# Non-local attention on 2 x 64 x 96 x 96: scores taken from x as loaded, rstd folded into y, y made once per half of the partitions and copied across

## The chip, the cores and the metric

One core of one Trainium2 chip. The metric is the device time in microseconds (us). The engines are PE (TensorE: matmuls, with their weight loads listed apart as PEld), DVE (VectorE), ACT (ScalarE), POOL (GpSimd) and SP (SyncE, here only a queue that issues DMAs).

## What is computed

```python
x, theta, phi, W: B=2, C=64, N=96*96=9216 pixels
f = group_norm(x)                 # 32 groups of 2 channels, over all pixels; (x - mean) * rstd
xt = theta(f)                     # [B, N, C]
y  = phi(f)                       # [B, C, N]
scores = einsum('bnc,bcm->bnm', xt, y)
attn = softmax(scores, axis=1)    # over n, for each m
z = einsum('bnm,bmc->bnc', attn, xt)
out = x + W(z)
```

Everything is float32. The two products with the 9216 x 9216 matrix (the scores, and attn with xt) are nearly all of the work. The 1x1 convolutions are folded into small matrices: the kernel needs only y = A f + y_b against f, and v = f WX + v_bias.

## The kernel before, in words

**Tiling.** m is cut into groups of 384 (3 blocks b of 128 partitions), 24 groups for each batch entry, 48 turns t in all. n is cut into 9 chunks j of 1024, each held as two halves of 512: channels of the first half on partitions 0 to 63, of the second on 64 to 127. So `g` (128 x 9 x 512) holds a whole normalised batch entry, and every matmul is a 64x64 one, of which four can be in the array at once: row half r (partitions 0 to 63 or 64 to 127 of the operands) and column half (which partitions of PSUM it writes).

**One step of PE** (j of turn t) is `scores` for three blocks (4 matmuls of 512 columns each, two for each row half, into a slot of a ring of three PSUM slots of 1024 columns) and then `second_products`, 12 matmuls of probs with v_scaled for chunks that are 10 and 11 steps older. A float32 matmul shows as two matmul records, so a step is 24 records of L273 and 24 of L282. `second_products` puts its row half 0 on one chunk and its row half 1 on the chunk before.

**What hangs on a slot.** DVE takes the negated row maximum of a slot (L475), ACT makes exp of it into `probs` (L395), and then the slot is free for the next scores. At the end of a turn DVE joins the maxima and, after the first maximum of the next turn, the sums (`join_sums`, which ends in `factor`, L500); POOL then makes `v_scaled` of that turn in three pieces (L583), which the second products need from j = 1 of the next turn.

**y and v.** At j = 5 (`PREPARE`) of turn t, between the second and the third block of the second products, PE makes y and v of group t + 1 in a ring slot (`make_yv`): x_group holds the group's 384 pixels, normalised by POOL (L561), on both halves of the partitions. v is 6 matmuls of 64 columns on row half 0 (L326), y is 2 of 384 columns on row half 1 (L329), one for each half of PSUM's partitions, so that y stands on both. DVE adds the biases and takes both out (L450, L456), which frees the slot.

**Batch entry 1.** Its statistics are taken in turn 22 (`SWAP - 1`) from a staging tile. In turn 23 (`SWAP`) POOL normalises chunk j of it from the staging tile into g once the scores of that chunk are through (L594, L595). `acc`, which starts as x and takes up the z of all 24 groups, is stored when turn 23's z is added, and loaded again with x of the other entry (`reload`).

Of the kernel before, what the change touches and what calls it, by code (L numbers as in the profile page):

```python
# [8 lines left out]
ALU = mybir.AluOpType  # L9
# [4 lines left out]
P = 128  # L14
HALF = 512
CHUNK = 2 * HALF
G = 3
# [4 lines left out]
UP_LAG = LOW_LAG + 1  # L22
ADD_LAG = UP_LAG + 1
# [5 lines left out]
def attention_kernel(nc, x, wide_weights, narrow_weights, out):  # L29
# [8 lines left out]

    B, C, N = x.shape
# [4 lines left out]
    GM = G * P  # L44
    SWAP = GROUPS - 1
# [5 lines left out]
    with ExitStack() as ctx:  # L51
# [55 lines left out]
        acc_loaded = [sem(f"acc_loaded{j}") for j in range(NCH)]  # L107
# [13 lines left out]
        g0_ready = sem("g0_ready")  # L121
        g_ready = sem("g_ready")
        group0_ready = sem("group0_ready")
        group_ready = sem("group_ready")
        y_full = sem("y_full")
        v_full = sem("v_full")
        yv_read = sem("yv_read")
        scores_made = sem("scores_made")
# [54 lines left out]
        def _(sp):  # L183
            for k in range(NCH // LOAD):
                js = slice(k * LOAD, (k + 1) * LOAD)
                sp.dma_start(acc[0:C, js, :], x_halves[0, 0, :, js, :]).then_inc(x0_loaded[k], 16)  # L186
# [8 lines left out]
            load_group(0, 1, 1)  # L195

# [12 lines left out]
            def reload(c):  # L209
                j = c % NCH  # L210
                sp.wait_ge(out_stored[j], 32)
                for h in range(2):
                    sp.dma_start(acc[h * C:(h + 1) * C, j, :], x_halves[1, h, :, j, :]).then_inc(acc_loaded[j], 16)

            def turn(t):
                if t + 2 < TG:
                    sp.wait_ge(v_full, t + 1)
                    sp.wait_ge(y_full, t + 1)
                    load_group((t + 2) // GROUPS, t + 2, t % 2)
                if t == SWAP - 1:  # L220
                    for n in range(NCH + 1):
# [3 lines left out]
                if t == SWAP:  # L225
                    for n in range(NCH + 1, 2 * NCH):
                        sp.wait_ge(g_ready, n - 1)
                        load_stage(n)
                for j in range(NCH):
                    if GROUPS <= t < GROUPS + 2:  # L230
# [3 lines left out]
                        if c >= 1 and (c - 1) // NCH == SWAP:  # L234
                            reload(c - 1)
# [8 lines left out]
        def _(pe):  # L244
# [11 lines left out]
            def scores(t, k):  # L256
# [3 lines left out]
                if b == 0:  # L260
                    if t % GROUPS == 0:
                        if t == 0 and j == 0:
                            pe.wait_ge(g0_ready, 1)
                        else:
                            pe.wait_ge(g_ready, (NCH if t else 0) + j)
# [361 lines left out]
```

## Time and profile before

| | |
|---|---|
| time, median of 3 runs | 2314.55 us (2314.15 to 2315.26) |
| the profiled execution's own time | 2315.22 us |
| its span, first to last instruction | 2313.4 us |
| PE busy | 2278.1 us, 98% |
| DVE busy | 1914.0 us, 83% |
| ACT busy | 1485.5 us, 64% |
| POOL busy | 275.2 us, 12% |
| mean granted TensorE clock | 0.998 |

The span is the stretch that the trace covers; 1.8 us of the execution's time lie around it. A share near 100% names the engine whose work sets the length over most of the span; where it waits, it waits for one of the others, and those places are few. PE's busy time says nothing on how many of its four 64x64 tiles are at work.

### The profile page before, as it was taken

The numbers are of one execution on the slowest core, as the hardware profiler recorded it, in microseconds if no ns is written. First come the engines' busy times: TensorE is split into PE (matmuls) and PEld (weight loads), VectorE is DVE, ScalarE is ACT, GpSimd is POOL, SyncE is SP. The second block draws the span as 40 slices with busy tenths as digits, with TensorE's granted clock in tenths as the row PEclk, the third lists the DMA queues.
The fourth block names the chain that finished last, engine by engine and source line by source line (L and its number), as shares of the span: only waits on it lengthen the run. The fifth ranks groups of instructions, "written<-read, shape, count | busy, mean of one in ns | idle before, by whom it ended". The sixth has DMA issues, their size and how long they took to land.

```text
span 2313.4 us, 49420 instructions
## 1 busy us (share of the span) xinstructions
PE 2278.1 (98%) x21520; PEld 1268.4 (55%) x21520; DVE 1914.0 (83%) x2166; ACT 1485.5 (64%) x2642; POOL 275.2 (12%) x214
## 2 busy tenths in 40 slices
PE   5999999999999999999999999999999999999999
PEld 1355555555555555555445555555555555555554
DVE  7888888888888888889878888888888888888884
ACT  5666666666666666666656666666666666666662
POOL 3100011000100010001410001000100011000100
PEclk9999999999999999999999999999999999999999
DMA  2000000000000000001130000000000000000001
GB/s 58 5 5 5 8 5 5 5 8 5 5 5 9 5 5 5 5 13 46 41 86 5 8 5 5 5 8 5 5 5 5 8 5 5 5 8 5 1 1 42
DMA packets 16426, 26.95 MB, mean 12 GB/s; under 512 B 3105, under 2 KB 9265, under 8 KB 16209
## 3 DMA queue, kind: packets, MB, share of 16 engines
q1 hardware_dynamic: 15504, 22.43, 3.7%
q8 instruction: 169, 2.77, 0.5%
q10 hardware_dynamic: 624, 1.18, 0.2%
q14 instruction: 49, 0.39, 0.1%
q0 software_dynamic: 80, 0.18, 0.0%
HBM read 19.06 MB, written 4.72 MB: 10 GB/s over the span
## 4 chain that ended last, share of the span: by engine, by line
PE 93%; issue 3%; DVE 1%; POOL 1%; DMA 0%; ACT 0%; SPq 0%; POOLq 0%
PE ring L273 46%; PE zbank L282 45%; PE ring L282 1%; POOL g L561 1%; DVE neg_max L475 1%; PE ring L326 1%; DMA acc<-x 0%; ACT probs L395 0%; PE ring L329 0%; POOL v_scaled L583 0%; DVE bn L515 0%; SPq L186 0%; PE ring L335 0%; DVE acc L467 0%; DVE y L438 0%
## 5 line engine op out<-in xcount | busy, mean ns | idle before, releaser
L395 ACT ACTIVATE probs<-ring,neg_max 128x1024 f32<-128x1024 f32 x1296 | 1433.5, 1111 | 790.1 <-DVE neg_max L475 790.1
L475 DVE TENSOR_REDUCE neg_max<-ring 128x1 f32<-128x1024 f32 x1296 | 1510.2, 1218 | 75.7 <-PE ring L273 74.7
L273 PE MATMUL ring<-g,y 64*64 64x512 f32 x10368 | 1342.1, 591 | 6.8 <-ACT probs L395 5.0
L282 PE MATMUL zbank<-probs,v_scaled 64*64 64x512 f32 x10128 | 1329.1, 590 | 5.6 <-POOL v_scaled L583 5.6
L273 PEld LDWEIGHTS ring<-g,y 64*64 64x64 f32 x10368 | 621.6, 133 | 528.6 <-issue 264.9
L282 PEld LDWEIGHTS zbank<-probs,v_scaled 64*64 64x64 f32 x10128 | 632.1, 133 | 457.7 <-issue 259.3
L470 DVE TENSOR_TENSOR acc<-zbank,acc 128x512 f32<-128x512 f32 x413 | 285.5, 691 | 245.2 <-PE zbank L282 242.9
L583 POOL TENSOR_TENSOR v_scaled<-v,factor 128x192 f32<-128x192 f32 x144 | 161.8, 1151 | 1953.9 <-DVE factor L500 1953.9
L395 ACT ACTIVATION_READ_ACCUMULATOR probs<-ring,neg_max 128x1 f32 x1296 | 252.3, 195 | 0.0
L561 POOL TENSOR_SCALAR x_group<-x_group,mean,rstd 128x384 f32<-128x384 f32 x47 | 77.3, 1645 | 6.7 <-DVE rstd L443 6.7
L450 DVE TENSOR_SCALAR y<-ring,made_weights 128x384 f32<-128x384 f32 x48 | 29.7, 618 | 28.3 <-PE ring L329 28.2
L329 PE MATMUL ring<-x_group,made_weights 64*64 64x384 f32 x192 | 39.7, 491 | 0.0
L282 PE MATMUL ring<-probs,v_scaled 64*64 64x512 f32 x240 | 31.4, 597 | 0.5
L326 PEld LDWEIGHTS ring<-made_weights,x_group 64*64 64x64 f32 x576 | 24.8, 136 | 12.3 <-issue 4.1
L326 PE MATMUL ring<-made_weights,x_group 64*64 64x64 f32 x576 | 25.1, 220 | 3.2 <-DVE x_group L505 3.1
L467 DVE SCALAR_TENSOR_TENSOR acc<-ring,wide_sb,acc 128x512 f32<-128x512 f32 x9 | 6.8, 752 | 19.0 <-PE ring L282 19.0
L561 POOL TENSOR_SCALAR g<-stage,mean,rstd 128x512 f32<-128x512 f32 x9 | 18.7, 2073 | 27.8 <-DMA stage<-x 27.8
L282 PEld LDWEIGHTS ring<-probs,v_scaled 64*64 64x64 f32 x240 | 9.5, 132 | 21.0 <-issue 11.8
L561 POOL TENSOR_SCALAR g<-acc,mean,rstd 128x512 f32<-128x512 f32 x8 | 16.7, 2088 | 18.1 <-DVE rstd L443 18.1
L456 DVE TENSOR_TENSOR v<-ring,made_weights 128x192 f32<-128x192 f32 x48 | 16.7, 347 | 0.0
L329 PEld LDWEIGHTS ring<-x_group,made_weights 64*64 64x64 f32 x192 | 13.1, 134 | 3.6 <-issue 0.5
L515 DVE BATCH_NORM_STATS2 bn<-acc 128x6 f32<-128x512 f32 x9 | 5.6, 682 | 9.0 <-DMA acc<-x 8.8
(47 smaller groups left out, 97.1 us busy)
## 6 DMA issues: line engine op xcount, KB each, us to landing
x_group<-x SPq DMA_DIRECT2D x96, 96.0 KB, 2.5
stage<-x SPq DMA_DIRECT2D x36, 128.0 KB, 2.7
out<-acc SPq DMA_DIRECT2D x36, 128.0 KB, 2.3
acc<-x SPq DMA_DIRECT2D x18, 128.0 KB, 2.7
acc<-x SPq DMA_DIRECT2D x3, 384.0 KB, 10.0
acc<-x ACTq DMA_DIRECT2D x3, 384.0 KB, 8.6
v_scaled<-narrow_weights POOLq DMA_DIRECT2D x1, 112.2 KB, 6.6
wide_sb<-wide_weights POOLq DMA_DIRECT2D x1, 64.5 KB, 8.6
```

What stands on the lines that cost most here:

```text
L273: last = nc.tensor.matmul(ring[half * C:(half + 1) * C, place_in, r * HALF:(r + 1) * HALF], y[rows, t % 2, b, half * C:(half + 1) * C], g[ ...
L282: last = nc.tensor.matmul(z_place(c)[h * C:(h + 1) * C, :], v_scaled[rows, group % 2, j, b, :], probs[rows, c % SLOTS, b, h * HALF:(h + 1) ...
L326: last_v = nc.tensor.matmul(ring[half * C:(half + 1) * C, place_in, b * C:(b + 1) * C], lower[:, m0:m0 + C], WX_T[0:C, :], start=True, sto ...
L329: last_y = nc.tensor.matmul(ring[half * C:(half + 1) * C, place_in, HALF:HALF + GM], A_T[C:P, :], upper, start=True, stop=True)
L395: nc.scalar.activation(probs[:, (NCH * t + j) % SLOTS, b, :], ring[:, slot("scores", t, k), :], ACT.Exp, bias=neg_max[:, t % 2, k:k + 1], ...
L450: nc.vector.tensor_scalar(y[:, parity, :, :].rearrange("p b m -> p (b m)"), ring[:, held_in, HALF:HALF + GM], y_b, None, ALU.add).then_inc ...
L456: nc.vector.tensor_tensor(v[:, parity, :, :], ring[:, held_in, 0:G * C].rearrange("p (b c) -> p b c", b=G), v_bias.unsqueeze(1).to_broadca ...
L467: ins = nc.vector.scalar_tensor_tensor(acc[:, at, :], z_place(c), W_b, acc[:, at, :], ALU.add, ALU.add)
L470: ins = nc.vector.tensor_tensor(acc[:, at, :], z_place(c), acc[:, at, :], ALU.add)
L475: nc.vector.tensor_reduce(neg_max[:, t % 2, k:k + 1], ring[:, slot("scores", t, k), :], AX.X, ALU.max, negate=True).then_inc(max_taken, 1)
L561: return nc.gpsimd.tensor_scalar(dst, src, mean[:, batch:batch + 1], rstd[:, batch:batch + 1], ALU.subtract, ALU.mult)
L583: nc.gpsimd.tensor_tensor(v_scaled[:, parity, j0:j1, :, :], v[:, parity, :, :].unsqueeze(1).to_broadcast([P, j1 - j0, G, C]), factor[:, j0 ...
```

## The change

The mean's part of a score, y[m] times mean times rstd, is the same for all n, and a softmax over n drops it. So scores are taken from x as it was loaded, in `raw` (where g was), and rstd is multiplied into y when DVE takes it out. g is never made: DVE's first chunk and POOL's 8 others at the start are gone, and so are POOL's 9 in turn 23. In turn 23 SP loads x of batch entry 1 right into raw, chunk by chunk, once the scores have read the old one (`load_raw`). acc is no longer loaded: the first group of each batch entry adds z to raw instead (`add_z`), and there waits until acc was stored. The staging tile serves the statistics alone.

y of a group is made once: each half of the partitions gets the 192 columns ("own") that it holds first, in two matmuls of 96 columns, one on each row half, so in four tiles in all. v's three blocks go to row half 0 (blocks 0 and 1) and 1 (block 2). DVE takes out 192 columns for y instead of 384. The other 192 columns of each half come from the other half by a DMA (`copy_y`, two for each group, 48 KB each), which SP issues when y is taken out, and the first scores of the group wait for both. Group 0 is made whole (`make_first_yv`).

```diff
+V_AT, V_STEP, Y_AT = 192, 192, 256
+    OWN = GM // 2
-        g = sb("g", [P, NCH, HALF])
+        raw = sb("raw", [P, NCH, HALF])
-        y = sb("y", [P, 2, G, P])
+        y = sb("y", [P, 2, GM])
...
+            def copy_y(t):
+                parity = t % 2
+                sp.wait_ge(yv_read, 2 * t + 1)
+                for h in range(2):
+                    own, other = slice(h * C, (h + 1) * C), slice((1 - h) * C, (2 - h) * C)
+                    sp.dma_start(y[other, parity, OWN:GM], y[own, parity, 0:OWN]).then_inc(y_copied[parity], 16)
...
-            def reload(c):
-                j = c % NCH
-                sp.wait_ge(out_stored[j], 32)
+            def load_raw(j):
+                sp.wait_ge(scores_made, UNITS * SWAP + G * j + G)
                 for h in range(2):
-                    sp.dma_start(acc[h * C:(h + 1) * C, j, :], x_halves[1, h, :, j, :]).then_inc(acc_loaded[j], 16)
+                    sp.dma_start(raw[h * C:(h + 1) * C, j, :], x_halves[1, h, :, j, :]).then_inc(raw_loaded[j], 16)
...
                 for j in range(NCH):
+                    if t == SWAP:
+                        load_raw(j)
+                    if j == PREPARE and t < TG - 1 and t != SWAP - 1:
+                        copy_y(t + 1)
...
                     if t and j == 0:
-                        pe.wait_ge(yv_read, 2 * t + 2)
+                        pe.wait_ge(yv_read, 2 * t + 1)
+                        pe.wait_ge(y_copied[t % 2], 32 * ((t + 1) // 2))
                 for r in range(2):
                     rows = slice(r * C, (r + 1) * C)
                     for half in range(2):
+                        m0 = (b * P + half * C + r * OWN) % GM
                         last = nc.tensor.matmul(
                             ring[half * C:(half + 1) * C, place_in, r * HALF:(r + 1) * HALF],
-                            y[rows, t % 2, b, half * C:(half + 1) * C], g[rows, j, :], start=True, stop=True)
+                            y[rows, t % 2, m0:m0 + C], raw[rows, j, :], start=True, stop=True)
...
+            def make_yv(t, place_in):
+                parity = t % 2
+                pe.wait_ge(group_ready, t)
+                for b in (0, 2, 1):
+                    r = b // 2
+                    rows = slice(r * C, (r + 1) * C)
+                    for half in range(2):
+                        m0 = b * P + half * C
+                        last = nc.tensor.matmul(
+                            ring[half * C:(half + 1) * C, place_in, V_AT + b * V_STEP:V_AT + b * V_STEP + C],
+                            x_group[rows, parity, m0:m0 + C], WX_T[rows, :], start=True, stop=True)
+                last_of_row = [None, None]
+                for half in range(2):
+                    for r in range(2):
+                        rows = slice(r * C, (r + 1) * C)
+                        m0 = half * OWN + r * OWN // 2
+                        at = r * HALF + Y_AT
+                        last_of_row[r] = nc.tensor.matmul(
+                            ring[half * C:(half + 1) * C, place_in, at:at + OWN // 2],
+                            A_T[rows, :], x_group[rows, parity, m0:m0 + OWN // 2], start=True, stop=True)
...
+                    nc.vector.tensor_scalar(y[:, parity, 0:OWN].rearrange("p (r n) -> p r n", r=2), y_made,
+                                            y_b, scale, ALU.add, ALU.mult).then_inc(yv_read, 1)
...
-                if group >= GROUPS:
-                    dve.wait_ge(acc_loaded[at], 32)
+                if group == GROUPS:
+                    dve.wait_ge(out_stored[at], 32)
+                if group % GROUPS == 0:
+                    ins = nc.vector.tensor_tensor(acc[:, at, :], z_place(c), raw[:, at, :], ALU.add)
...
             normalise(x_group[:, 0, :], x_group[:, 0, :], 0).then_inc(group0_ready, 1)
-            normalise(g[:, 0, :], acc[:, 0, :], 0).then_inc(g0_ready, 1)
...
-            pool.wait_ge(rstd_made, 1)
-            for j in range(1, NCH):
-                normalise(g[:, j, :], acc[:, j, :], 0).then_inc(g_ready, 1)
...
-                if t == SWAP:
-                    for j in range(NCH):
-                        n = NCH + j
-                        pool.wait_ge(stage_loaded, 32 * (n + 1))
-                        pool.wait_ge(scores_made, UNITS * SWAP + G * j + G)
-                        normalise(g[:, j, :], stage[:, :], 1).then_inc(g_ready, 1)
```

`make_first_yv` has v's six matmuls on row half 0 as before, but ahead of y's, and y as four matmuls of 192 columns on row half 1 instead of two of 384.

Three places in the order of the instructions. The first is PE's queue around `make_yv` of group 2, in the middle of the second products of j = 5 of turn 1 (made_weights holds the folded matrices). Before:

```order
L273 MATMUL ring<-g,y 64x512 x12
L282 MATMUL zbank<-probs,v_scaled 64x512 x8
L326 MATMUL ring<-made_weights,x_group 64x64
L329 MATMUL ring<-x_group,made_weights 64x384
L326 MATMUL ring<-made_weights,x_group 64x64
L329 MATMUL ring<-x_group,made_weights 64x384
L326 MATMUL ring<-made_weights,x_group 64x64 x4
L282 MATMUL zbank<-probs,v_scaled 64x512 x4
```

and of the change, at the same place:

```order
L283 MATMUL ring<-raw,y 64x512 x12
L292 MATMUL zbank<-probs,v_scaled 64x512 x8
L353 MATMUL ring<-made_weights,x_group 64x64 x6
L362 MATMUL ring<-x_group,made_weights 64x96 x4
L292 MATMUL zbank<-probs,v_scaled 64x512 x4
L283 MATMUL ring<-raw,y 64x512 x12
```

The block stands between the same second products; it has 10 matmuls instead of 8, v's all ahead of y's.

The second is POOL's queue around turn 23, from the x_group of group 24 to that of group 25. Before:

```order
L561 TENSOR_SCALAR x_group<-x_group,mean,rstd 128x384
L561 TENSOR_SCALAR g<-stage,mean,rstd 128x512 x9
L583 TENSOR_TENSOR v_scaled<-v,factor 128x192
L583 TENSOR_TENSOR v_scaled<-v,factor 128x384
L583 TENSOR_TENSOR v_scaled<-v,factor 128x1152
L561 TENSOR_SCALAR x_group<-x_group,mean,rstd 128x384
```

and of the change:

```order
L603 TENSOR_SCALAR x_group<-x_group,mean,rstd 128x384
L621 TENSOR_TENSOR v_scaled<-v,factor 128x192
L621 TENSOR_TENSOR v_scaled<-v,factor 128x384
L621 TENSOR_TENSOR v_scaled<-v,factor 128x1152
L603 TENSOR_SCALAR x_group<-x_group,mean,rstd 128x384
```

The nine instructions between x_group and v_scaled are gone, and turn 23 looks like every other turn.

The third is SP's queue from turn 22 on, in the change (stage feeds the statistics, L211; L224 is `load_raw`, L207 `copy_y`, L218 a store):

```order
L211 DMA stage<-x 64x512 x14
L207 DMA y<-y 64x192 x2
L211 DMA stage<-x 64x512 x4
L196 DMA x_group<-x 64x384 x2
L224 DMA raw<-x 64x512 x12
L207 DMA y<-y 64x192 x2
L224 DMA raw<-x 64x512 x6
L196 DMA x_group<-x 64x384 x2
L218 DMA out<-acc 64x512 x4
L207 DMA y<-y 64x192 x2
L218 DMA out<-acc 64x512 x8
```

Each copy of y stands behind the transfers of the steps before it, and ahead of those of the steps after it.

## Rows read from the trace of the kernel before

**Rows 1.** The page: span, and busy time of each engine.

```profile
span 2313.4 us, 49420 instructions
...
PE 2278.1 (98%) x21520; PEld 1268.4 (55%) x21520; DVE 1914.0 (83%) x2166; ACT 1485.5 (64%) x2642; POOL 275.2 (12%) x214
```

**Rows 2.** The waits, whole run: who waited for whom, us, times, longest.

```profile
PE zbank L282 <- POOL v_scaled L583: 5.6, 1, 5.6
```

**Rows 3.** The chain of work, 137 to 182 us: start, us, what.

```profile
137.93 2.58 PE ring L273 x24
...
179.13 2.58 PE ring L273 x24
```

**Rows 4.** The timeline of PE at group 3's block of y and v.

```profile
136.26 0.49 PE L329 MATMUL ring<-x_group,made_weights 64*64 64x384 f32 x2
136.32 0.46 PE L326 MATMUL ring<-made_weights,x_group 64*64 64x64 f32 x10
136.59 0.49 PE L329 MATMUL ring<-x_group,made_weights 64*64 64x384 f32 x2
...
136.67 1.27 PE L282 MATMUL zbank<-probs,v_scaled 64*64 64x512 f32 x8
```

**Rows 5.** The timeline of PE, first v matmul of groups 5 and 23.

```profile
230.04 0.40 PE L326 MATMUL ring<-made_weights,x_group 64*64 64x64 f32 x8
...
1075.95 0.40 PE L326 MATMUL ring<-made_weights,x_group 64*64 64x64 f32 x8
```

**Rows 6.** Windows, group 23 to 24 to 26: PE, PEld, DVE, ACT, POOL; clock.

```profile
1075.95:1124.71 48.76, 48.72 (x457) 20.17 (x453) 44.93 (x65) 31.09 (x56) 11.51 (x8) 1.00 0.16 43
1124.71:1227.21 102.50, 96.88 (x900) 51.95 (x896) 79.31 (x89) 61.63 (x111) 22.11 (x14) 0.97 0.25 64
```

**Rows 7.** The timeline of DVE, POOL and PE at the start of turn 24.

```profile
1144.54 0.19 DVE L500 TENSOR_TENSOR factor<-correction,inv_total 128x27 f32<-128x27 f32 x1
...
1152.58 2.07 POOL L561 TENSOR_SCALAR g<-stage,mean,rstd 128x512 f32<-128x512 f32 x1 [3.35 <-DMA stage<-x]
1154.62 3.37 POOL L583 TENSOR_TENSOR v_scaled<-v,factor 128x192 f32<-128x192 f32 x3
1155.18 5.39 PE L282 MATMUL zbank<-probs,v_scaled 64*64 64x512 f32 x24 [5.62 <-POOL v_scaled L583]
```

**Rows 8.** The timeline in an ordinary turn: POOL's v_scaled, then weight loads.

```profile
250.34 0.51 POOL L583 TENSOR_TENSOR v_scaled<-v,factor 128x192 f32<-128x192 f32 x1 [41.99 <-DVE factor L500]
...
253.81 0.40 PEld L273 LDWEIGHTS ring<-g,y 64*64 64x64 f32 x8 [0.46 <-ACT probs L395]
254.30 0.78 PEld L282 LDWEIGHTS zbank<-probs,v_scaled 64*64 64x64 f32 x8
```

**Rows 9.** The timeline of DVE and PE at the start.

```profile
21.01 0.91 DVE L505 TENSOR_SCALAR g<-acc,mean,rstd 128x512 f32<-128x512 f32 x1
...
21.25 0.90 PE L329 MATMUL ring<-x_group,made_weights 64*64 64x384 f32 x1
...
21.94 0.86 PE L329 MATMUL ring<-x_group,made_weights 64*64 64x384 f32 x2
22.86 0.62 DVE L450 TENSOR_SCALAR y<-ring,made_weights 128x384 f32<-128x384 f32 x1 [0.93 <-PE ring L329]
...
23.89 5.65 PE L273 MATMUL ring<-g,y 64*64 64x512 f32 x32 [1.09 <-DVE v L456]
```

**Rows 10.** The timeline of PE after group 1's block, in turn 0.

```profile
48.52 3.08 PE L273 MATMUL ring<-g,y 64*64 64x512 f32 x24 [0.53 <-ACT probs L395]
```

**Rows 11.** The page's DMA issues: KB each, median us from issue to landing.

```profile
x_group<-x SPq DMA_DIRECT2D x96, 96.0 KB, 2.5
...
acc<-x SPq DMA_DIRECT2D x3, 384.0 KB, 10.0
```

**Rows 12.** The timeline of DVE at group 3's y and v.

```profile
137.14 0.62 DVE L450 TENSOR_SCALAR y<-ring,made_weights 128x384 f32<-128x384 f32 x1 [0.52 <-PE ring L329]
137.68 0.35 DVE L456 TENSOR_TENSOR v<-ring,made_weights 128x192 f32<-128x192 f32 x1
```

More of the change, by code:

```diff
@@ L106, in attention_kernel @@
         stage_loaded = sem("stage_loaded")
-        acc_loaded = [sem(f"acc_loaded{j}") for j in range(NCH)]
+        raw_loaded = [sem(f"raw_loaded{j}") for j in range(NCH)]
         out_stored = [sem(f"out_stored{j}") for j in range(NCH)]
@@ L185, in _ @@
                 js = slice(k * LOAD, (k + 1) * LOAD)
[L186 removed]
+                sp.dma_start(raw[0:C, js, :], x_halves[0, 0, :, js, :]).then_inc(x0_loaded[k], 16)
             def load_group(batch, t, parity):
@@ L260, in scores @@
                 if b == 0:
[L261 to L265, printed above, removed]
+                    if t == GROUPS:
+                        pe.wait_ge(raw_loaded[j], 32)
                     if t == 0 and j == 0:
@@ L325, in make_yv @@
                         m0 = b * P + half * C
-                        last_v = nc.tensor.matmul(ring[half * C:(half + 1) * C, place_in, b * C:(b + 1) * C],
+                        last_v = nc.tensor.matmul(ring[half * C:(half + 1) * C, 0, b * C:(b + 1) * C],
                                                   lower[:, m0:m0 + C], WX_T[0:C, :], start=True, stop=True)
-                        if b == 0:
-                            last_y = nc.tensor.matmul(ring[half * C:(half + 1) * C, place_in, HALF:HALF + GM],
-                                                      A_T[C:P, :], upper, start=True, stop=True)
@@ L331, in make_yv @@
-                last_y.then_inc(y_full, 1)
-                last_v.then_inc(v_full, 1)
+                for half in range(2):
+                    for part in range(2):
+                        m0 = (half + part) % 2 * OWN
+                        at = HALF + part * OWN
+                        last_y = nc.tensor.matmul(ring[half * C:(half + 1) * C, 0, at:at + OWN],
+                                                  A_T[C:P, :], upper[:, m0:m0 + OWN], start=True, stop=True)
+                last_v.then_inc(row0_full, 1)
@@ new lines, in make_first_yv @@
+                last_y.then_inc(row1_full, 1)
+            def make_yv(t, place_in):
[10 more added lines that the diff above has]
+                last_of_row = [None, None]
+                for half in range(2):
+                    for r in range(2):
[5 more added lines that the diff above has]
+                            A_T[rows, :], x_group[rows, parity, m0:m0 + OWN // 2], start=True, stop=True)
+                last_of_row[0].then_inc(row0_full, 1)
+                last_of_row[1].then_inc(row1_full, 1)
@@ L381, in _ @@
                 js = slice(k * LOAD, (k + 1) * LOAD)
-                act.dma_start(acc[C:P, js, :], x_halves[0, 1, :, js, :]).then_inc(x0_loaded[k], 16)
+                act.dma_start(raw[C:P, js, :], x_halves[0, 1, :, js, :]).then_inc(x0_loaded[k], 16)
             act.wait_ge(table_ready, 1)
@@ L514, in _ @@
                 for j in range(k * LOAD, (k + 1) * LOAD):
-                    nc.vector.bn_stats(bn[:, j, :], acc[:, j, :]).then_inc(bn_taken, 1)
+                    nc.vector.bn_stats(bn[:, j, :], raw[:, j, :]).then_inc(bn_taken, 1)
             aggregate(0)
```

58 lines of the change are left out of this document (27 added, 31 removed).

## The prediction, as it was put on record

> **What bounds the kernel now.** I read the page first: PE is busy 2278.1 of 2313.4 us [rows 1]. So I looked for two things: what PE's own stream consists of, and where it stops. The chain of work is PE alone for long stretches. Eight steps start 179.13 - 137.93 = 41.20 us apart [rows 3], 5.150 us for a step, in which each of the four tiles runs 12 records of 512 columns: 0.429 us each, 0.84 ns a column. Nothing in the change touches that part.
>
> The rest of a turn is the block that makes y and v. Groups 5 and 23 start theirs 1075.95 - 230.04 = 845.91 us apart [rows 5]; over 18 turns that is 46.995 us each. Nine steps are 46.350, so the block costs 0.645 us. That is just what y's two records of 384 columns take on row half 1: 768 x 0.84 ns = 0.645. The timeline shows the tiles of the other row half done sooner. v's first record on row half 0 starts at 136.32 and the second products come back there at 136.67 [rows 4]: six records for each tile in 0.35 us, 58 ns a record (its 64 columns alone would be 54), while y's second pair only starts at 136.59. Row half 1 sets the length, row half 0 has 0.3 us to spare.
>
> PE stops for POOL's v_scaled once in the whole run [rows 2]. The last factor of turn 23 was there at 1144.54 + 0.19, but POOL's queue had two normalisations of g in front, the last from 1152.58 to 1154.65, waiting for the staging tile; v_scaled came after it and PE started at 1155.18, 5.62 us late [rows 7]. In an ordinary turn POOL starts v_scaled at 250.34 and the second products that need it load at 254.30 [rows 8], 4 us to spare. After the stop PE was slow too: its 24 records took 5.39 us for 2.58 [rows 7, 3], and the mean granted clock of that stretch is 0.97 where its neighbour has 1.00 [rows 6]: 0.03 x 102.5 us, or about 6 us at the lower of the two levels (1.2 for 2.4 GHz), after it had stood still. Together: groups 24 to 26 lie 102.50 us apart [rows 6] for 2 x 46.995 = 93.99, so this one place costs 8.5 us.
>
> **The block, new.** Row half 0 gets four short v records and two y records of 96 columns a tile: 4 x 58 ns + 2 x (96 x 0.84 = 81, and 2 more, half of what the short record shows above its columns) = 0.232 + 0.166 = 0.40 us. Row half 1 gets 2 x 58 + 166 = 0.28 us. The longer counts: 0.645 - 0.40 = 0.245 us saved a block. From both sides: with columns alone, 224 x 1.68 ns = 0.376, it saves 0.27; if the row halves took turns (10 pairs of records one after the other: 6 x 58 + 4 x 83 = 0.68 us), it would cost 0.035 more. I take 0.245, as the two row halves were seen side by side in rows 4, each at its own pace. It counts in groups 2 to 47: 46 blocks. Group 1's lies in turn 0, where the scores behind it wait for ACT to free a slot (48.52, 0.53 us idle) [rows 10]. 46 x 0.245 = **11.3 us less** (12.4 and -1.6 at the ends).
>
> The Trainium skill speaks against such small pieces: TensorEngine Tiling (Array Packing), section Performance Considerations, has some 60 cycles of overhead in each matmul and advises against splitting a dimension that is already small. Taken as 25 ns added to each of row half 0's six records, the block would be 0.376 + 0.15 = 0.526 us and the saving an estimated 5.5 us. By the row above a 64-column record costs 4 ns over its columns, so the sum goes by the row.
>
> **The switch of the batch entry.** POOL's nine instructions in turn 23 are gone and v_scaled follows the factor directly, as in rows 8. Nothing late takes its place: raw of chunk j is loaded a whole turn (47 us) ahead of its use, against 2.5 us for a transfer [rows 11]. **8.5 us less**; the bounds are 8.5 (all) and 0 (another wait at the same point).
>
> **The start.** DVE's g (0.91 us from 21.01) and POOL's eight run beside PE's first block, for which DVE then still waits 0.93 us [rows 9]: removing them gives nothing. But v now stands ahead of y in that block. Before, y's first record started at 21.25 and its second pair at 21.94, 0.69 apart, at the lower clock; y has the same columns now, on the same row half. At best it starts as before (0). If it starts only with v's last record it is 5 x 0.107 = 0.5 us late (64 columns at twice 0.84 ns), and if its two column halves then also wait for each other by two records of 192 columns (2 x 0.32), 1.2. In rows 4 y (136.26) started before v (136.32) though v stands first, so tiles take their records some way ahead, but not six: I take **0.3 us more**.
>
> **Costs at nothing.** DVE takes out 192 columns of y for 384 (0.62 us [rows 12]), hidden either way: its slot is needed again only by the third block of scores after it, over 1.5 us later. The wait on the copies: y is out by about 137.76 [rows 12], two DMAs land 2.5 us on (by the nearest, the x_group loads [rows 11]), at 140.3, and the scores that need them start three steps after the block, at 136.3 + 0.6 + 15.4 = 152: 12 us of cover. Behind the waiting copy in SP's queue stand only the next x_group load, not needed for a turn, and the loads of raw or the stores, a turn early too. The load of acc that went, and the new wait of `add_z` for a store nine steps old, are off PE's path. The matmuls of mean and variance in turn 23 (48.76 us for 46.995 [rows 6]) stay as they are.
>
> **Sum.** 2315.22 - 11.3 - 8.5 + 0.3 = 2295.7 for the profiled execution, which lay 0.67 above the median: **2295.0 us**.
>
> **Rivals.**
> - *The block does not get shorter (0.08).* The change would not do what it says: the four tiles' short records go one after another, 0.68 us. 2314.55 - 8.5 + 0.3 + 1.6 = 2308. For it: no row has short records on both row halves at once. Against it: rows 4. The Trainium skill, TensorE: Matmul & The Clock Gate, section Step-by-step: what each phase is for, has matmuls stay in program order, which would lead here too; the y records at 136.26 that overtook the v's at 136.32 speak against it.
> - *The saving runs into ACT (0.06).* In each turn, in the second step, weight loads wait 0.46 us for ACT (253.81) [rows 8], since DVE's `join_sums` has put off the maxima. PE does not stop for it: one row half is ahead and loses its lead there. If the lagging half has under 0.15 us to spare, a turn gets 0.1 shorter instead of 0.245: 46 x 0.1 = 4.6, and 2301.7.
> - *The switch keeps its stop (0.04).* Something else, a load of raw or DVE's wait for a store, ends last at turn 24: 2295.0 + 8.5 = 2303.5. Against it: both are a turn early.
> - *The copies come late (0.02), the slower side.* The first scores of 47 turns wait for the landing. From y's taking out to its use there are 14 us; the longest transfers of the trace take 10.0 (384 KB) [rows 11] against 2.5 for 96 KB. It decides from 14 us on, and to end slower than before the copies must land 0.42 us beyond that (19.5 / 47).
> - *More gain (0.02)*: columns alone in the block and no delay at the start, 2293.5 or less.
>
> **How the numbers follow.** My forecast has 0.78, with its own range of 2293 to 2298. To leave out no more than 2 in 10, the range goes from 2292.5 to 2304.0: it takes in the ACT case and the kept stop, and leaves out the block that stays long and the late copies. This kernel's runs differ by 0.05%; about 0.2% (4.6 us) is what a measurement can tell from none. All cases but the late copies end under 2309.9, the unshortened block only just: faster 0.95, same 0.03, slower 0.02.
>
> **What would show it.** Right: blocks of y and v 46.75 us apart in the chain of steps; second products back on row half 0 about 0.40 us after v's first record; no wait of PE for v_scaled, and a clock of 1.00 from group 24 to 26, 93.5 us apart; the first scores at 24.2. Wrong: PE waiting for a DMA of y at the head of a turn, intervals of 46.9 or more, or a wait for ACT on PE itself in the second step.

## The result, and the profile after

The changed kernel takes 2296.24 us (median of 6 runs, 2295.72 to 2296.52) against 2314.53 us (6 runs, 2313.94 to 2315.26): 18.3 us less, a ratio of 0.9921 with a 95% interval of 0.9911 to 0.9932. The forecast was 2295.0 us in a range of 2292.5 to 2304.0. The page of the changed kernel, span and busy time of each engine:

```profile
span 2294.4 us, 49640 instructions
PE 2264.7 (99%) x21712; PEld 1056.0 (46%) x21712; DVE 1908.3 (83%) x2165; ACT 1485.9 (65%) x2642; POOL 240.2 (10%) x197
```

PE is still the engine that sets the length [rows 1]; it is busy for 13.4 us less and idle for 5.6 us less (29.7 for 35.3). POOL lost 35.0 us, none of which counts by itself. Its block of y and v for group 3 now, in the timeline of PE:

```profile
136.94 0.40 PE L353 MATMUL ring<-made_weights,x_group 64*64 64x64 f32 x9
137.12 0.29 PE L362 MATMUL ring<-x_group,made_weights 64*64 64x96 f32 x1
...
137.24 0.33 PE L362 MATMUL ring<-x_group,made_weights 64*64 64x96 f32 x6
137.34 1.09 PE L292 MATMUL zbank<-probs,v_scaled 64*64 64x512 f32 x8
```

The second products come back at 137.34, 0.40 us after v's first record, where y's row half was busy for 0.645 us before (the prediction's working from [rows 4]). These two times are of row half 1, which goes first here (by the order of the records and by the signal that its last y record gives). Row half 0 is 0.06 us behind at both ends (137.00 and 137.40) and takes 0.40 us too, with its six records close together. Row half 1 has records for 0.28 us alone, but does not get ahead by it: its two v records would be over at 137.06, and its first y record starts at 137.12. The first v record of groups 4 and 23 in the same view:

```profile
183.69 0.34 PE L353 MATMUL ring<-made_weights,x_group 64*64 64x64 f32 x8
...
1071.91 0.34 PE L353 MATMUL ring<-made_weights,x_group 64*64 64x64 f32 x8
```

888.22 us for 19 turns is 46.748 us a turn, for 46.995 [rows 5]. The windows from group 23 to 24 and from 24 to 26 (busy time of PE, PEld, DVE, ACT, POOL; then the granted clock):

```profile
1071.91:1120.32 48.41, 48.37 (x461) 19.31 (x456) 44.63 (x65) 30.97 (x56) 5.02 (x4) 1.00 0.18 52
1120.32:1213.75 93.43, 93.43 (x908) 44.29 (x904) 79.20 (x89) 61.75 (x111) 10.01 (x8) 1.00 0.18 44
```

93.43 us instead of 102.50 [rows 6], PE busy for all of it, clock 1.00. The factor of turn 23 and what POOL does after it, in the timeline:

```profile
1139.92 0.19 DVE L543 TENSOR_TENSOR factor<-correction,inv_total 128x27 f32<-128x27 f32 x1
1140.19 3.37 POOL L621 TENSOR_TENSOR v_scaled<-v,factor 128x192 f32<-128x192 f32 x3 [36.33 <-DVE factor L543]
```

v_scaled starts at once; it lay 9.9 us behind the factor in [rows 7]. The start, in the timeline (DVE's x_group, PE's first block, DVE's y, PE's first scores):

```profile
20.32 0.48 DVE L548 TENSOR_SCALAR x_group<-x_group,mean,rstd 128x384 f32<-128x384 f32 x1
...
20.95 0.58 PE L332 MATMUL ring<-made_weights,x_group 64*64 64x64 f32 x6 [3.15 <-DVE x_group L548]
21.23 0.59 PE L338 MATMUL ring<-x_group,made_weights 64*64 64x192 f32 x2
...
21.60 1.18 PE L338 MATMUL ring<-x_group,made_weights 64*64 64x192 f32 x6
22.94 0.68 DVE L489 TENSOR_SCALAR y<-ring,made_weights,rstd 128x384 f32<-128x384 f32 x1 [2.14 <-PE ring L338]
23.94 6.46 PE L283 MATMUL ring<-raw,y 64*64 64x512 f32 x32 [1.16 <-DVE v L498]
```

and of the kernel before, DVE's x_group:

```profile
20.62 0.48 DVE L505 TENSOR_SCALAR x_group<-x_group,mean,rstd 128x384 f32<-128x384 f32 x1
```

Here y's first record starts 0.28 us after v's (20.95) where both started together (21.24 and 21.25), and the first scores 3.62 us after x_group, for 3.27 (20.62 to 23.89 [rows 9]). They start at 23.94, not at the 24.2 that the prediction named, because x_group itself came 0.30 us sooner in this execution. The first 32 score records take 6.46 us for 5.65 [rows 9]. One window of PE's, before and then after (busy time and records, granted clock), tells why:

```profile
28.00:29.00 1.00, 1.00 (x16) 1.00 0.00 0
28.00:29.00 1.00, 1.00 (x8) 1.00 0.00 0
```

The granted clock reads 1.00 in both, but this microsecond holds twice as many of the same records in the kernel before as in the change. So PE rose to its full rate later in the profiled execution of the change.

The two profiled spans differ by 19.0 us. Along the chain of blocks that is +0.6 up to group 1's block (47.75 for 47.11), 0.0 from there to group 4's (135.94 in both), -4.7 to group 23's, -0.3 to group 24's, -9.1 to group 26's, -5.2 to group 47's and -0.4 to the end.

### The profile page after: what moved, and what is told of

Same layout as the page of the kernel before. It is cut to its first block, busy times and chain, and to the rows that moved or that the text cites. A ratio compares the mean times of both kernels' runs of the same rounds, so it can differ in the third digit from the quotient of the medians.

```text
span 2294.4 us, 49640 instructions
## 1 busy us (share of the span) xinstructions
PE 2264.7 (99%) x21712; PEld 1056.0 (46%) x21712; DVE 1908.3 (83%) x2165; ACT 1485.9 (65%) x2642; POOL 240.2 (10%) x197
## 4 chain that ended last, share of the span: by engine, by line
PE 98%; DVE 1%; ACT 0%; DMA 0%; issue 0%; SPq 0%; DVEq 0%
PE ring L283 48%; PE zbank L292 47%; PE ring L292 1%; DVE neg_max L518 1%; ACT probs L429 0%; PE ring L362 0%; DMA raw<-x 0%; PE ring L353 0%; DVE bn L558 0%; PE ring L369 0%; PE ring L338 0%; PE ring L332 0%; SPq L191 0%; DVE acc L510 0%; DVE y L472 0%
## 5 line engine op out<-in xcount | busy, mean ns | idle before, releaser
L283 PE MATMUL ring<-raw,y 64*64 64x512 f32 x10368 | 1221.2, 591 | 7.1 <-ACT probs L429 5.3
L292 PE MATMUL zbank<-probs,v_scaled 64*64 64x512 f32 x10128 | 1199.6, 589 | 0.0
L283 PEld LDWEIGHTS ring<-raw,y 64*64 64x64 f32 x10368 | 513.8, 133 | 615.1 <-issue 554.3
L292 PEld LDWEIGHTS zbank<-probs,v_scaled 64*64 64x64 f32 x10128 | 504.7, 133 | 556.4 <-issue 556.2
L513 DVE TENSOR_TENSOR acc<-zbank,acc 128x512 f32<-128x512 f32 x395 | 273.1, 691 | 225.8 <-PE zbank L292 223.7
L494 DVE TENSOR_SCALAR y<-ring,made_weights,rstd 128x192 f32<-128x192 f32 x47 | 22.4, 477 | 22.1 <-PE ring L362 22.1
L353 PEld LDWEIGHTS ring<-made_weights,x_group 64*64 64x64 f32 x564 | 24.2, 134 | 21.9 <-issue 20.5
L508 DVE TENSOR_TENSOR acc<-zbank,raw 128x512 f32<-128x512 f32 x18 | 12.5, 692 | 10.5 <-PE zbank L292 10.4
L362 PE MATMUL ring<-x_group,made_weights 64*64 64x96 f32 x376 | 20.9, 256 | 0.0
L558 DVE BATCH_NORM_STATS2 bn<-raw 128x6 f32<-128x512 f32 x9 | 5.6, 682 | 8.8 <-DMA raw<-x 8.8
L510 DVE SCALAR_TENSOR_TENSOR acc<-zbank,wide_sb,acc 128x512 f32<-128x512 f32 x9 | 6.8, 751 | 5.2 <-PE zbank L292 5.2
```

Source lines behind the costliest of these rows:

```text
L283: last = nc.tensor.matmul(ring[half * C:(half + 1) * C, place_in, r * HALF:(r + 1) * HALF], y[rows, t % 2, m0:m0 + C], raw[rows, j, :], st ...
L292: last = nc.tensor.matmul(z_place(c)[h * C:(h + 1) * C, :], v_scaled[rows, group % 2, j, b, :], probs[rows, c % SLOTS, b, h * HALF:(h + 1) ...
L353: last = nc.tensor.matmul(ring[half * C:(half + 1) * C, place_in, V_AT + b * V_STEP:V_AT + b * V_STEP + C], x_group[rows, parity, m0:m0 + ...
L362: last_of_row[r] = nc.tensor.matmul(ring[half * C:(half + 1) * C, place_in, at:at + OWN // 2], A_T[rows, :], x_group[rows, parity, m0:m0 + ...
L494: nc.vector.tensor_scalar(y[:, parity, 0:OWN].rearrange("p (r n) -> p r n", r=2), y_made, y_b, scale, ALU.add, ALU.mult).then_inc(yv_read, 1)
L510: ins = nc.vector.scalar_tensor_tensor(acc[:, at, :], z_place(c), W_b, acc[:, at, :], ALU.add, ALU.add)
```

## The experiments

Each kernel ran beside the kernel before on the same chip; that one's median lay between 2314.17 and 2314.54 us in all of them. Edits are against the changed kernel where nothing else is said.

### Scores from raw alone

```diff
-                for b in (0, 2, 1):
-                    r = b // 2
...
+                lower, upper = x_group[0:C, parity, :], x_group[C:P, parity, :]
+                for b in range(G):
+                    for half in range(2):
+                        m0 = b * P + half * C
+                        last_v = nc.tensor.matmul(ring[half * C:(half + 1) * C, place_in, b * C:(b + 1) * C],
+                                                  lower[:, m0:m0 + C], WX_T[0:C, :], start=True, stop=True)
+                        if b == 0:
+                            last_y = nc.tensor.matmul(ring[half * C:(half + 1) * C, place_in, HALF:HALF + GM],
+                                                      A_T[C:P, :], upper, start=True, stop=True)
...
-                        copy_y(t + 1)
```

> The change without its block in four tiles: scores from raw with rstd in y, but y and v made as before (y whole, two matmuls of 384 columns on row half 1) and no copies. My theory (the gain is a block shorter by 0.247 us in each turn, plus the stop at turn 24): blocks stay 46.995 us apart, groups 24 to 26 lie 94.0 us apart instead of 102.5, no wait of PE for v_scaled; 8.5 us under the kernel before, about 2306.0 us. Rival (the switch's gain hangs on the shorter block or on the copies' order in SP's queue): a stop is left at turn 24, and the time is over 2308.

2306.95 us, ratio 0.9967 (0.9955 to 0.998), 7.5 us less than before. The first v record of groups 4 and 23 in PE's timeline:

```profile
183.31 0.34 PE L326 MATMUL ring<-made_weights,x_group 64*64 64x64 f32 x6
...
1076.21 0.34 PE L326 MATMUL ring<-made_weights,x_group 64*64 64x64 f32 x6
```

That is 46.995 us a turn, as before, and PE has no wait for v_scaled; groups 24 and 25 lie 46.80 us apart. So this half removes the stop without any help from the block, as my theory had it. The medians lie 7.5 us apart, the two profiled spans 8.4 (2305.0 and 2313.4).

### The block and the copies alone

The kernel before, with `make_yv`, `make_first_yv`, `copy_y` and the two steps of `take_yv` from the change; g stays, and with it the loads of the staging tile in turn 23, so in that turn the copies stand behind one of them in SP's queue.

```diff
-                            y[rows, t % 2, b, half * C:(half + 1) * C], g[rows, j, :], start=True, stop=True)
+                            y[rows, t % 2, m0:m0 + C], g[rows, j, :], start=True, stop=True)
```

> The kernel before with the new block and the copies of y alone; g is still normalised by POOL and DVE. My theory: blocks 46.75 us apart, the stop of 5.6 us for v_scaled and the low clock after it still there (24 to 26: 102.0 us), 44 to 46 blocks x 0.247 = 11 us less, 0.3 to 0.9 more at the start: about 2304.0 us. Rival (raw and block are not independent): intervals other than 46.75, or a sum of the two parts' gains that misses the 18.3 us of the change by over 2 us.

2304.86 us, ratio 0.9959 (0.9944 to 0.9973), 9.6 us less. Blocks are 46.748 us apart, and in the list of waits the stop is there, with a second one that nobody expected:

```profile
PE zbank L300 <- POOL v_scaled L630: 4.7, 1, 4.7
...
PE ring L291 <- DMA y<-y: 1.7, 1, 1.7
```

The stop for v_scaled is 4.7 us and not 5.6, but ahead of it, at the head of turn 24, PE waits 1.7 us for the copies of y. In this kernel SP issues them at 1136.65, 2.7 us before PE goes on with the scores at 1139.37, as they stand behind a load of the staging tile that waits for POOL. Together groups 24 to 26 lie 102.58 us apart here, for 102.50 [rows 6]. So the late-copies rival of the prediction came true in one turn of this kernel. In the change these loads are gone from turn 23, and the wait with them. The two halves' gains come to 7.5 + 9.6 = 17.1 us of the change's 18.3. The 1.2 us that are missing are within what this wait and the spread of these runs (2303.81 to 2306.16) can make.

### v on row half 0, the own columns of y on row half 1

```diff
-                for b in (0, 2, 1):
-                    r = b // 2
-                    rows = slice(r * C, (r + 1) * C)
+                for b in range(G):
                     for half in range(2):
...
+                        last_v = nc.tensor.matmul(ring[half * C:(half + 1) * C, place_in, b * C:(b + 1) * C],
+                                                  x_group[0:C, parity, m0:m0 + C], WX_T[0:C, :],
+                                                  start=True, stop=True)
+                        if b == 0:
+                            last_y = nc.tensor.matmul(
+                                ring[half * C:(half + 1) * C, place_in, HALF:HALF + OWN], A_T[C:P, :],
+                                x_group[C:P, parity, half * OWN:(half + 1) * OWN], start=True, stop=True)
```

> The change with all of v (three blocks, 6 records of 64 columns a tile) on row half 0 and the own 192 columns of y in one piece on row half 1 (2 records a tile). My theory (the block costs what its longer row half takes): row half 0 0.35 us, row half 1 0.32 us, so blocks 46.70 us apart instead of 46.748 and 2.1 us less than the change, about 2294.1 us. Rival (the block costs by its number of records or by its columns in sum): 16 records instead of 20 for the same columns; by records 0.395 x 16/20 = 0.32 and 46.67 us apart, by columns no change, 46.748.

2294.17 us, ratio 0.9912 (0.9897 to 0.9927), 2.1 us less than the change. PE's timeline at group 4's and group 23's block:

```profile
183.73 0.33 PE L355 MATMUL ring<-x_group,made_weights 64*64 64x192 f32 x2
...
1071.03 0.33 PE L355 MATMUL ring<-x_group,made_weights 64*64 64x192 f32 x2
```

887.30 / 19 = 46.700 us. With the nine steps (46.350) the block is 0.35 us, the six records of v on row half 0. Had the number of records counted it would have been 46.67, had the columns in sum, 46.748.

### The change's pieces, put on the wrong row half

```diff
-                for b in (0, 2, 1):
-                    r = b // 2
-                    rows = slice(r * C, (r + 1) * C)
+                for b in range(G):
+                    rows = slice(0, C)
```

> The change with v's third block moved to row half 0 as well, y still in four tiles: same records and columns as the change, only the balance differs. My theory (longer row half): row half 0 takes 6 x 58 + 2 x 81 ns = 0.51 us, blocks 46.86 us apart, 46 x 0.115 = 5.3 us more than the change, about 2301.6 us. Rival (records or columns in sum): 46.748 us apart and no change from 2296.2 us.

2301.25 us, ratio 0.9943 (0.9928 to 0.9958), 5.0 us more than the change. The first v record of groups 4 and 23:

```profile
183.70 0.34 PE L352 MATMUL ring<-made_weights,x_group 64*64 64x64 f32 x6
...
1074.13 0.34 PE L352 MATMUL ring<-made_weights,x_group 64*64 64x64 f32 x6
```

890.43 / 19 = 46.865 us a turn: a block of 0.515 us, 6 x 58 + 2 x 83 ns. The same 20 matmul records, the same columns, and only their split over the row halves differs. This and the run before decide it: the longer row half is what a block costs.

The shorter row half gains nothing by being short here. PE's timeline at group 3's block:

```profile
135.91 1.09 PE L292 MATMUL zbank<-probs,v_scaled 64*64 64x512 f32 x8
136.83 0.45 PE L352 MATMUL ring<-made_weights,x_group 64*64 64x64 f32 x9
137.07 0.29 PE L361 MATMUL ring<-x_group,made_weights 64*64 64x96 f32 x1
...
137.29 1.09 PE L292 MATMUL zbank<-probs,v_scaled 64*64 64x512 f32 x8
```

Row half 1 is through with its second products at 135.91 + 2 x 0.43 = 136.77, and its first y record starts only at 137.07, with the fifth of row half 0's six v records begun. In the run before, with y's matmuls between v's, y on row half 1 started at once, 0.43 us after the last second products there (183.73). What holds it when all of v stands ahead was not tested.

### POOL's nine instructions without the loads

```diff
+                if t == SWAP:
+                    for j in range(NCH):
+                        pool.wait_ge(scores_made, UNITS * SWAP + G * j + G)
+                        normalise(stage[:, :], stage[:, :], 1).then_inc(pool_step, 1)
+                        pool.wait_ge(pool_step, j + 1)
```

> The change with nine normalisations of 128x512 back in POOL's queue in turn 23, between x_group and v_scaled, each after the scores of its chunk as before, but worked in place on the staging tile, with no load between them (they are of no use to the output). Theory A (the stop at turn 24 came from the wait for the staging tile's loads, 3.4 us before each instruction, not from POOL's work): the ninth is over some 2 us after the last scores of turn 23, ahead of the factor, so no stop and 2296.2 us. Theory B (POOL's instructions themselves were the hold-up, as I told it in the prediction): a stop of several us for v_scaled, up to 2304.7 us.

2296.66 us, ratio 0.9922 (0.9907 to 0.9937), and no stop. In POOL's timeline v_scaled comes 0.14 us after the factor is there (1140.15 + 0.19), with all nine done, the first four of them one behind the other:

```profile
1104.07 8.59 POOL L604 TENSOR_SCALAR stage<-stage,mean,rstd 128x512 f32<-128x512 f32 x4
...
1140.48 3.37 POOL L622 TENSOR_TENSOR v_scaled<-v,factor 128x192 f32<-128x192 f32 x3 [3.33 <-issue]
```

Theory A holds: POOL's work was not the hold-up. In the kernel before each normalisation but the first stands behind 3.3 to 4.0 us of waiting for the staging tile (3.35 in [rows 7]), which could only be loaded again when the one before had been read. The first had begun late, at 1108.23, behind rstd, while the scores of its chunk were long through; and with load and work at 5.54 us a round (1108.23 to 1152.58 in eight) against PE's steps of 5.15, the nine could not catch up. Without the loads they do.

### POOL late by three instructions

```diff
+                    if t == GROUPS:
+                        for i in range(3):
+                            normalise(stage[:, :], stage[:, :], 1).then_inc(pool_step, 1)
+                            pool.wait_ge(pool_step, i + 1)
```

> The change with three normalisations of 2.07 us each put in front of v_scaled in turn 24 alone (they are of no use to the output): v_scaled comes 6.3 us later where it has about 4.1 to spare. Expected a stop of PE of about 2.2 us. If the clock falls only after a stop as long as that of before (5.6 us), the cost is 2.2 us and the granted clock stays at its upper level: 2298.4 us. If any stop of 2 us brings the lower level, there are 3 us more: 2301.3 us.

2300.07 us, ratio 0.9937 (0.9922 to 0.9952), 3.8 us more than the change. PE's timeline:

```profile
1141.75 2.80 PE L284 MATMUL ring<-raw,y 64*64 64x512 f32 x24
1146.90 4.50 PE L293 MATMUL zbank<-probs,v_scaled 64*64 64x512 f32 x24 [2.35 <-POOL v_scaled L626]
```

and the window around it:

```profile
1145.00:1155.00 10.00, 8.10 (x60) 2.81 (x64) 4.77 (x6) 4.00 (x9) 6.26 (x5) 0.83 0.00 0
```

The stop is 2.35 us, and the clock fell too: 0.83 over 10 us is 3.4 us at the lower level, and 24 records took 4.50 us for 2.80. So this stop costs 1.5 us or more on top of itself: 2.35 + 1.7 by the rows, 3.8 in all by the medians. The expectation of 3 us on top was too high for this one; before it was 2.9 on top of 5.6, 8.5 in all.

### The copies issued later

```diff
-                        if n == PREPARE + 1:
-                            copy_y(t + 1)
...
-                    if j == PREPARE and t < TG - 1 and t != SWAP - 1:
+                    if j == NCH - 1 and t < TG - 1:
+                        sp.wait_ge(scores_made, UNITS * t + UNITS)
                         copy_y(t + 1)
```

> The change with the copies of y issued only when the last scores of the turn are through, 15 us later than in the change: what is left before their use are the second products of the last step, 2.6 us, against 1.9 us to landing. Theory (12 us of cover, a landing in about 2 us): no wait of PE for a copy, 2296.2 us, or a few tenths a turn where the landing takes over 2.6. Rival (the copies are near their limit as it is): every turn waits, tens of us more.

2314.32 us, ratio 1.0 (0.9991 to 1.0009): 18.1 us more than the change, all of its gain. The timeline at the head of a turn:

```profile
247.94 2.83 PE L291 MATMUL zbank<-probs,v_scaled 64*64 64x512 f32 x24
248.27 1.12 SPq L207 DMA_DIRECT2D y<-y  x2
...
250.83 0.24 PEld L282 LDWEIGHTS ring<-raw,y 64*64 64x64 f32 x8 [0.94 <-ACT probs L428]
...
250.86 0.66 PE L282 MATMUL ring<-raw,y 64*64 64x512 f32 x4
```

SP sees the last scores at 248.27, 0.3 us after the second products began; it spends 1.12 us on issuing the two copies, and the weights of the next scores are loaded at 250.83, 2.56 us after the first issue, although a copy lands in 1.9. The second products end at 250.52 (247.94 + 2.58), so PE loses 0.34 us. The column of releasers names ACT for it, but the exps around it end at 250.1 and 251.2, not at the load. By the time it is the copy, and the chain of work at the head of turn 24 names it:

```profile
1144.64 0.54 SPq L207
...
1145.22 1.92 DMA y<-y
...
1147.28 2.76 PE ring L282 x21
```

One issue, 0.58 us with the gap behind it, then 1.92 to the landing of the second copy: 248.27 + 2.50 = 250.77, and the load follows at 250.83. Up to group 23 turns are 47.04 us apart, 0.29 more, and from group 26 on 47.09, 0.34 more. The first of them loses 2.3, as no second products stand in turn 0 to cover the copy, and turn 24 loses 1.6, as the copies stand behind the last loads of raw in SP's queue. My expectation took the landing for the whole cost; the second copy's issue comes in between. The stops of 0.3 us brought no low clock: no turn in the middle costs more than its stop.

### The copies with no cover

Against the run before:

```diff
+                        if t:
+                            sp.wait_ge(z_done, NCH * t - 1)
```

> As the run before, but the copies are issued when the second products of the turn's last step are through too, so that nothing covers them: the late-copies rival of the prediction made real. Expected a stop of PE at the head of each of 47 turns of 1.9 us for the landing and 0.1 to 0.3 for the semaphores, 47 x 2.1 = 99 us more than the change, about 2395 us, and more if the clock falls after such stops. If much less, PE hides part of a late copy by itself.

2502.98 us, ratio 1.0812 (1.0794 to 1.083): 206.7 us more than the change, twice what was expected. The list of waits:

```profile
PE ring L284 <- DMA y<-y: 125.1, 46, 3.1
```

and a window behind one of the stops:

```profile
113.00:118.00 5.00, 5.00 (x36) 1.90 (x32) 3.65 (x7) 1.98 (x3) 1.85 (x3) 0.66 0.11 33
```

PE stops 46 times for 2.7 us, not 2.1, and behind a stop the clock falls: the mean of 0.66 over 5 us is 0.34 x 5 = 1.7 us of work lost. Stops and clock come to 4.4 us, all of the 4.4 us that a turn is longer.

### The last version with the first block interleaved

Against the version with v on row half 0 and y on row half 1:

```diff
-                for half in range(2):
-                    for part in range(2):
-                        m0 = (half + part) % 2 * OWN
-                        at = HALF + part * OWN
-                        last_y = nc.tensor.matmul(ring[half * C:(half + 1) * C, 0, at:at + OWN],
-                                                  A_T[C:P, :], upper[:, m0:m0 + OWN], start=True, stop=True)
+                        if b < 2:
+                            at = HALF + b * OWN
+                            n0 = (half + b) % 2 * OWN
+                            last_y = nc.tensor.matmul(ring[half * C:(half + 1) * C, 0, at:at + OWN],
+                                                      A_T[C:P, :], upper[:, n0:n0 + OWN], start=True, stop=True)
```

> The version with v on row half 0 and the own columns of y on row half 1, and in the first block v's and y's matmuls again in turns, as in the kernel before, instead of v ahead of y. Blocks 46.70 us apart as without this edit. If v ahead of y is what the start lost, the first scores start 3.4 us after DVE's x_group instead of 3.6, 0.2 us less in all: 2293.9 us. Rival (the start's loss is DVE's longer instruction for y and the time at which the clock rises, neither of them touched): no change from 2294.2.

2293.66 us (2293.19 to 2293.99), ratio 0.9911 (0.9896 to 0.9926), the fastest here: 20.5 us under the kernel before of its session, 2.6 under the change. PE's and DVE's timeline at the start:

```profile
20.55 0.48 DVE L539 TENSOR_SCALAR x_group<-x_group,mean,rstd 128x384 f32<-128x384 f32 x1
...
23.90 1.13 PE L283 MATMUL ring<-raw,y 64*64 64x512 f32 x4 [1.17 <-DVE v L489]
```

The first scores start 3.35 us after x_group, where v ahead of y had 3.61 to 3.62. So v ahead of y cost 0.26 us. The median moved by 0.5 against its sister of another session, which the start alone does not explain and the spread of sessions may.

### join_sums longer by 0.4 us

```diff
+                for i in range(2):
+                    nc.vector.tensor_tensor(max_diff[:, :], chunk_sum[:, parity, :], correction[:, :], ALU.mult
+                                            ).then_inc(dve_step, 1)
+                    dve.wait_ge(dve_step, LINKS * t + 2 + i)
```

> The change with two more small DVE instructions of 0.18 us each in join_sums (their result is not used), 0.4 us between the first and the second maximum of each turn. It asks how near the ACT case of the prediction is. In the kernel before and in the change weight loads wait up to 0.48 us for ACT in the second step of a turn, and PE itself does not. If PE has under 0.4 us to spare there, a turn gets longer by what is missing: with 0.15 us to spare 47 x 0.25 = 12 us more, about 2308; if it has more than 0.4 to spare, 2296.2 us.

2309.19 us, ratio 0.9979 (0.997 to 0.9989), 13.0 us more. The first v record of groups 4 and 23, with the added pair in DVE's timeline:

```profile
184.73 0.34 PE L353 MATMUL ring<-made_weights,x_group 64*64 64x64 f32 x10
...
1078.05 0.34 PE L353 MATMUL ring<-made_weights,x_group 64*64 64x64 f32 x10
...
250.71 0.40 DVE L536 TENSOR_TENSOR max_diff<-chunk_sum,correction 128x27 f32<-128x27 f32 x2
```

893.32 / 19 = 47.017 us a turn, 0.27 more for 0.42 us added (two instructions and the gap behind each). It is lost where the prediction had put the ACT case, in the scores of the second step of a turn, which take 3.08 us where the change's take 2.80:

```profile
253.54 3.08 PE L283 MATMUL ring<-raw,y 64*64 64x512 f32 x24
```

PE had about 0.15 us to spare for ACT there. The ACT case of the prediction did not happen, but it was that near.

## Why the prediction was right, and where it was off

**The block.** Row half 0 was forecast at 0.40 us and 46.75 us a turn; measured 0.40 and 46.748. The rule behind it, that the longer row half is the price, held in four splits: 0.645, 0.515, 0.40 and 0.35 us. The rival of a block that stays long is dead. What did not come true is row half 1's 0.28 us: it takes 0.40 us too, in step with row half 0. That changes nothing in the price, which the longer one sets, and in the versions with y's matmuls between v's each row half did keep its own pace. The overhead for each matmul in the Trainium skill (TensorEngine Tiling (Array Packing), Performance Considerations), added to each record as the prediction's estimate had it, would have given 46.88. The page itself has a matmul of 1 column take as long as one of 60, so it speaks of a floor and not of an addition, and the 58 ns for 64 columns here, 4 over the columns alone, agree with that.

**Number of blocks.** I counted 46. From group 1's block to group 4's the two kernels take the same 135.94 us, so the blocks of groups 2 and 3 gave nothing: 0.5 us of the 1.2 by which the forecast missed. No wait took the gain. PE's timeline of the kernel before, at the blocks of groups 2, 4 and 5:

```profile
89.02 0.55 PE L329 MATMUL ring<-x_group,made_weights 64*64 64x384 f32 x2
...
89.62 0.28 PE L326 MATMUL ring<-made_weights,x_group 64*64 64x64 f32 x4
...
183.05 0.40 PE L326 MATMUL ring<-made_weights,x_group 64*64 64x64 f32 x8
183.26 0.49 PE L329 MATMUL ring<-x_group,made_weights 64*64 64x384 f32 x2
...
230.25 0.49 PE L329 MATMUL ring<-x_group,made_weights 64*64 64x384 f32 x2
```

Row half 1, with the longer list, begins group 2's block 0.60 us ahead of row half 0, group 3's 0.06 us ahead (136.26 and 136.32 [rows 4]), group 4's 0.21 us behind, and it stays 0.21 behind (230.25 and 230.04 [rows 5]). While it had a lead to use up, a turn took what row half 0 took: group 3's block comes 46.70 us after group 2's and group 4's 46.73 after that, not 46.995. The price of 0.645 us holds from group 4 on. The prediction put it on every block after the first, without a look at which row half led there.

**The switch.** Forecast 8.5 us, measured 9.07 - 2 x 0.247 = 8.6 in the profiles, and 7.5 in the medians for that half of the change alone. In the other kernel that has the stop it was 4.7 us with 1.7 of waiting for a copy ahead of it, and the interval about the same, 102.58. Whether the place costs less in other executions no trace shows. The size was right, the cause told imprecisely: I said POOL's nine instructions stood in front of v_scaled. They did, but with nothing to wait for they would have been through in time. The single staging tile's load and use in turns was the hold-up.

**The start.** Forecast 0.3 us more, measured 0.35, of which 0.26 are v ahead of y (shown by interleaving them). The rest, 0.08, stays in the interleaved version, where DVE's y takes 0.68 us for 0.62. A further 0.6 us in the profiled execution is PE's full rate, which came later. Not a consequence of the change: the run with three late POOL instructions has the change's start word for word, and its first 32 score records take 5.66 us, not 6.46.

```profile
24.15 5.66 PE L284 MATMUL ring<-raw,y 64*64 64x512 f32 x32 [1.16 <-DVE v L499]
```

**The copies.** In the change they are issued at 138.28, land by about 140.8 (0.58 + 1.92 later) and are needed at 153.65, so they have 13 us of cover. The forecast said 12: its 152 us for the first scores left out the third block of the second products (0.86 us) behind the block, and its 14 us from y's taking out to its use is low by as much. The late versions bear out that nothing is lost until the cover is used up. What lies past it costs its own length where the stop is 0.3 us and more than that where it is 2.7, since the clock falls then.

**What is open.** The medians moved by 18.3 us where the profiled spans moved by 19.0. The profiled execution of before lay 0.7 us above its median; why is not known. That is the other part of the forecast's miss of 1.2 us, as it took these 0.7 us off both kernels alike.

## What to carry to other kernels

Where PE's array is used in tiles, add up each row half's records by itself: the longer one is the price, once it has no lead left over the other, and moving one 64-column piece between them was worth 5 us in 2300 here. Work that loads, uses and reloads a single buffer at 5.5 us a round beside steps of 5.15 cannot catch up once it is late, and that shows only where something queued behind it on the same engine is needed. And before making a transfer part of the path, count its issues with its landing: two small copies took 2.6 us where one lands in 1.9, and exposed by 2.7 us they cost the clock as well.

## What the runs showed of the hardware

- Records on different tiles do not wait for program order: y's matmuls started before v's that stand ahead of them [rows 4], and where the two alternate each row half ran at its own pace. With all six v matmuls ahead, row half 1 did not use the time that it had to spare (137.12 in the change, 137.07 in the version on the wrong row half). TensorE: Matmul & The Clock Gate in the Trainium skill (Step-by-step: what each phase is for) has matmuls stay in order; with 64x64 tiles this trace says otherwise.
- 64-column float32 records follow each other on one tile every 58 ns (54 by columns alone), also with short records on the other row half at the same time (row half 0 in the change: six records, four short ones among them, in 0.40 us).
- After a stop of PE of 2.35 us the granted clock was at its lower level for 3.4 us, after 5.6 us for about 6, and after each of 46 stops of 2.7 us for 3.4. After stops of 0.3 us it stayed at its upper level.
- At the start PE came to its full rate at different times with the same instructions in front: 32 score records took 5.66 us in one execution and 6.46 in another.
